# A relational graph layer on one core: one-hots of tails in one instruction, steps reordered, the first split of W on VectorE

**Profile.** How to read it: one execution, slowest core, us unless ns; L and a number is a source line. 1 busy time by engine, 2 the same in 40 slices (tenths; PEclk the granted TensorE clock), 3 DMA queues, 4 the chain that set the end, 5 groups by cost and what they waited for, 6 DMA issues and landing times.

```text
span 439.2 us, 8773 instructions
## 1 busy us (share of the span) xinstructions
PE 428.7 (98%) x2510; PEld 238.9 (54%) x2510; DVE 323.8 (74%) x706; ACT 212.0 (48%) x453; POOL 225.7 (51%) x209
## 2 busy tenths in 40 slices
PE   8999999999999999998999999999999999999995
PEld 5445554555455455545665665565565566566544
DVE  4998889888989997787847766676774776765144
ACT  5477767776776557133523522432352352153433
POOL 5147667666762003925539726744852973675200
PEclk9999999999999999999999999999999999999999
DMA  8844232233123327213302322312031141921011
GB/s 277 290 73 110 96 123 39 107 98 121 47 100 104 119 46 154 33 28 64 107 17 45 120 31 39 110 30 51 17 112 29 41 126 17 157 30 31 15 46 73
DMA packets 38037, 35.96 MB, mean 82 GB/s; under 512 B 30335, under 2 KB 30716, under 8 KB 35950
## 3 DMA queue, kind: packets, MB, share of 16 engines
q1 hardware_dynamic: 32942, 30.66, 27.9%
q10 hardware_dynamic: 2592, 4.72, 3.6%
q0 software_dynamic: 2464, 0.11, 0.5%
HBM read 27.54 MB, written 1.38 MB: 66 GB/s over the span
## 4 chain that ended last, share of the span: by engine, by line
PE 87%; DVE 9%; issue 2%; DVEq 1%; ACT 1%
PE bank L1175 30%; PE bank L1335 28%; PE bank L1311 13%; DVE oh L1022 7%; PE bank L1359 5%; PE bank L1216 5%; PE bank L1196 2%; PE bank L1239 2%; PE bank L1247 1%; PE bank L1185 1%; DVE t L959 1%; PE bank L1203 1%; DVE oh L1017 1%; DVE acc L940 0%; ACT acc L670 0%
## 5 line engine op out<-in xcount | busy, mean ns | idle before, releaser
L1335 PE MATMUL bank<-Hb 128*128 (+1 forms) x700 | 164.7, 379 | 0.0
L1175 PE MATMUL bank<-whl,XT 128*128 128x512 f16 x600 | 141.7, 378 | 0.0
L1335 PEld LDWEIGHTS bank<-Hb 128*128 128x128 f16 x700 | 68.2, 98 | 65.2
L1022 DVE TENSOR_SCALAR oh<-iota,edges 128x210 f16<-128x210 f16 x240 | 99.1, 481 | 0.0
L565 POOL DMA_INDIRECT table<-code_i,table_at x76 | 75.7, 996 | 43.7 <-issue 43.7
L1175 PEld LDWEIGHTS bank<-whl,XT 128*128 128x128 f16 x600 | 56.5, 97 | 55.5
L491 POOL TENSOR_TENSOR Hb<-t,Hb 128x512 f32 (+1 forms) x30 | 34.7, 1156 | 94.1 <-ACT Hb L684 94.1
L684 ACT ACTIVATE Hb<-t 128x512 f32 (+1 forms) x30 | 18.9, 630 | 114.4 <-DVE t L959 59.5
L1017 DVE TENSOR_TENSOR oh<-iota,edges 128x768 f16<-128x768 f16 x40 | 48.8, 1219 | 29.1 <-PE bank L1216 29.1
L497 POOL TENSOR_TENSOR whl<-wf,whl 128x512 f16<-128x512 f32 x28 | 36.3, 1318 | 35.0 <-ACT whl L661 34.8
L1080 DVE TENSOR_TENSOR Hb<-bank,Hb 128x512 f16<-128x512 f32 x50 | 34.5, 691 | 14.6 <-ACT Hb L756 14.4
(11 more groups left out here) (112 smaller groups left out, 450.9 us busy)
## 6 DMA issues: line engine op xcount, KB each, us to landing
wf<-in_w_dram SPq DMA_DIRECT2D x16, 1024.0 KB
bias<-in_b_dram ACTq DMA_DIRECT2D x17, 256.0 KB, 3.3
table<-code_i,table_at POOLq DMA_INDIRECT x76
wf<-in_w_dram SPq DMA_DIRECT2D x2, 512.0 KB, 7.1
acc<-in_xt_dram SPq DMA_DIRECT2D x1, 1024.0 KB, 5.7
Hb<-in_x_dram SPq DMA_DIRECT2D x1, 1024.0 KB
out_dram<-Hb SPq DMA_DIRECT2D x4, 256.0 KB
Hb<-in_xt_dram SPq DMA_DIRECT2D x3, 320.0 KB, 5.0
```

The lines of the kernel that those rows point to most:

```text
L1022: last = v.tensor_scalar(oht[:, par, j, :], iota1[:, 0:TW], edges[:, 1, ds(c, 1)], None, ALU.is_equal)
L1175: last = nc.tensor.matmul(dest[:, :], XT[:, k, xh, m * P:(m + 1) * P], whl[:, wslot, wh, k * D:(k + 1) * D], start=(k, xh, wh) == mm[0] an ...
L1335: last = nc.tensor.matmul(bank[nb][:, :], lhs[:, kb, nb * P:(nb + 1) * P], Hb[:, ds(slots[d], 1), kb, hl, :].rearrange("p a d -> p (a d)") ...
```

**Old kernel.**

| | before |
|---|---|
| time, median of 3 runs | 440.88 us (440.31 to 440.9) |
| profiled execution: time, span | 440.94 us, 439.2 us |
| TensorE busy | 428.7 us (98%) |
| VectorE busy | 323.8 us (74%) |
| ScalarE busy | 212.0 us (48%) |
| GpSimd busy | 225.7 us (51%) |
| heads' one-hots, VectorE L1017 | 40 instructions, 48.8 us, mean 1219 ns |
| tails' one-hots, VectorE L1022 | 240 instructions, 99.1 us, mean 481 ns; median 267 ns, longest 1345 ns |
| chain that ended last | TensorE 87%, VectorE 9% |

**Task.**

```python
h_self = input @ W_self.T + b_self
H_all = jnp.einsum('rod,nd->rno', W_rel, input) + b_rel[:, None, :]      # W_rel: 16 x 512 x 512
msg_to_heads = H_all[rel, tails]
msg_to_tails = H_all[rel + R, heads]
agg = segment_sum(msg_to_heads, heads) + segment_sum(msg_to_tails, tails)
out = layernorm(x + relu(h_self + agg))
```

**Modification.** Four things. (1) In the relations after the seeded stage, the six one-hots of a unit's tails are one tensor_tensor of 128x1260 instead of six tensor_scalars of 128x210; the seeded stage keeps the six. (2) TensorE's list P2 has a1 after part 2 (was 4) and a2 after part 7 (was 9), h3 stays after part 8; VectorE gets an order of its own, DVE_STEPS, and ScalarE evicts unit 1 before it makes the t parts, and unit 2 before the next W. (3) The first high part of W_self is made by VectorE on a semaphore of its own, no longer by ScalarE. (4) 36 products of zeros instead of 40.

```diff
--- before.py
+++ after.py
@@ -69,7 +69,7 @@
 UPR = R * NB
 SEEDED = G2 * 2 * NB
 SEED_LEAD = 3
-WARM_UP = 40
+WARM_UP = 36
 
 
 
@@ -126,8 +126,11 @@
 
 
 
-P2 = [("a", 0), ("h", 0), None, ("h", 1), ("a", 1), None, ("h", 2), None, ("h", 3), ("a", 2), ("h", 4), None,
+P2 = [("a", 0), ("h", 0), ("a", 1), ("h", 1), None, None, ("h", 2), ("a", 2), ("h", 3), None, ("h", 4), None,
       ("a", 3), ("h", 5), None, ("h", 6), ("a", 4), None, ("h", 7), None]
+
+DVE_STEPS = [("h", 0), ("a", 0), ("h", 1), ("a", 1), ("h", 2), ("h", 3), ("a", 2), ("h", 4), ("h", 5), ("a", 3),
+             ("h", 6), ("h", 7), ("a", 4)]
 
 
 SORTED_AT = QUADS
@@ -280,6 +283,7 @@
         zeros_done = sem("zeros_done")
         x_hi = sem("x_hi")
         x_lo = sem("x_lo")
+        w_self_hi = sem("w_self_hi")
         w_hi = sem("w_hi")
         w_lo = sem("w_lo")
         w_sc = sem("w_sc")
@@ -614,7 +618,6 @@
 
             act.wait_ge(x_first, 16)
             x_high(0, 0, FIRST_X)
-            w_self_high(0)
             act.wait_ge(x_in[0], 16)
             x_high(0, FIRST_X, NP)
             for k in range(1, KD):
@@ -775,12 +778,12 @@
                     unit(0)
                     late_bias(rnd, k, odd)
                     late_high(rnd, k, odd, 0)
+                    unit(1)
                     for j in range(4):
                         t_high(rnd, k, odd, j)
-                    unit(1)
                     late_high(rnd, k, odd, 1)
+                    unit(2)
                     next_w((0, 1))
-                    unit(2)
                     next_w((2, 3))
                     unit(3)
                     late_high(rnd, k, odd, 2)
@@ -857,13 +860,19 @@
 
             def x_low(k):
 
-                dve.wait_ge(x_hi, 2 * k + 2 + (k == 0))
+                dve.wait_ge(x_hi, 2 * k + 1 + (k == 0))
                 v.scalar_tensor_tensor(XT[:, k, 1, :], x_stage[:, k, :], X_SCALE, XT[:, k, 0, :],
                                        ALU.mult, ALU.subtract).then_inc(x_lo, 1)
 
             def w_self_low(k):
 
-                dve.wait_ge(x_hi, 2 * k + 2 + (k > 0))
+                if k == 0:
+
+                    dve.wait_ge(ws_in[0], 16)
+                    v.tensor_scalar(whl[:, 1, 0, 0:D], wf[:, 1, 0:D], W_SCALE, None, ALU.mult).then_inc(w_self_hi, 1)
+                    dve.wait_ge(w_self_hi, 1)
+                else:
+                    dve.wait_ge(x_hi, 2 * k + 2)
                 v.scalar_tensor_tensor(whl[:, 1, 1, k * D:(k + 1) * D], wf[:, 1, k * D:(k + 1) * D], W_SCALE,
                                        whl[:, 1, 0, k * D:(k + 1) * D], ALU.mult, ALU.subtract)\
                     .then_inc(x_lo, 1)
@@ -1010,16 +1019,21 @@
                                            code[:, j:j + 1], ALU.is_equal, ALU.mult)
                 last.then_inc(placed_done, 1)
 
-            def one_hots(U, u_local, par):
+            def one_hots(U, u_local, par, one_by_one=False):
 
                 dve.wait_ge(a_mm, U * 2 + 1)
                 T = TS * CAP_T
                 v.tensor_tensor(ohh[:, par, :, :], iota1[:, 0:P].unsqueeze(1).to_broadcast([P, T, P]),
                                 edges[:, 0, ds(u_local * T, T)].unsqueeze(2).to_broadcast([P, T, P]),
                                 ALU.is_equal)
-                for j in range(T):
-                    c = u_local * T + j
-                    last = v.tensor_scalar(oht[:, par, j, :], iota1[:, 0:TW], edges[:, 1, ds(c, 1)], None,
+                if one_by_one:
+                    for j in range(T):
+                        c = u_local * T + j
+                        last = v.tensor_scalar(oht[:, par, j, :], iota1[:, 0:TW], edges[:, 1, ds(c, 1)], None,
+                                               ALU.is_equal)
+                else:
+                    last = v.tensor_tensor(oht[:, par, :, :], iota1[:, 0:TW].unsqueeze(1).to_broadcast([P, T, TW]),
+                                           edges[:, 1, ds(u_local * T, T)].unsqueeze(2).to_broadcast([P, T, TW]),
                                            ALU.is_equal)
                 last.then_inc(a_oh, 1)
 
@@ -1087,7 +1101,7 @@
                     if n == SORTED_AT:
                         take_sorted(rnd)
                     if n in HOT_AT:
-                        one_hots(rnd * UPR + HOT_AT[n], HOT_AT[n], HOT_AT[n] % 2)
+                        one_hots(rnd * UPR + HOT_AT[n], HOT_AT[n], HOT_AT[n] % 2, one_by_one=True)
                     if n == SORTED_AT - 1:
                         count_rounds(rnd)
 
@@ -1095,7 +1109,7 @@
 
                     u = (i + 1) * NB
                     up = (1 + par) % 2
-                    for what, j in filter(None, P2):
+                    for what, j in DVE_STEPS:
                         if what == "a":
                             if j + 2 < NB + ahead:
                                 one_hots(rnd * UPR + u + j + 2, u + j + 2, (up + j) % 2)
@@ -1188,11 +1202,15 @@
 
             for k in range(KD - 1):
                 for low, (xh, wh) in enumerate(((0, 0), (0, 1), (1, 0)) if k == 0 else ((0, 0), (1, 0), (0, 1))):
-                    pe.wait_ge(x_hi, 2 * k + 2 + (k > 0))
+                    if k == 0:
+                        pe.wait_ge(w_self_hi, 1)
+                        pe.wait_ge(x_hi, 1)
+                    else:
+                        pe.wait_ge(x_hi, 2 * k + 2)
                     pe.wait_ge(x_lo, 2 * k + low)
                     for m in range(NB):
                         if (k, low, m) == (0, 0, FIRST_X // P):
-                            pe.wait_ge(x_hi, 3)
+                            pe.wait_ge(x_hi, 2)
                         nc.tensor.matmul(bank[m][:, :], XT[:, k, xh, m * P:(m + 1) * P],
                                          whl[:, 1, wh, k * D:(k + 1) * D], start=(k, xh, wh) == (0, 0, 0),
                                          stop=False)
```

**Estimate beforehand.** TensorE was taken to set the pace in the fill before about 20 us and the six relations. Gains of 0.2 + 4.0 + 1.3 = 5.5 us, kept at 5.1, gave 435.8 us, range 434.3 to 438.4 us.

**Effect.** The edit saved 1.3% of the run time.

| | before | after |
|---|---|---|
| time, median of 4 executions | 440.81 us (440.31 to 440.9) | 435.07 us (434.72 to 435.2) |
| ratio, 95% interval | | 0.9871 (0.9854 to 0.9888) |
| profiled execution: time, span | 440.94, 439.2 us | 435.03, 432.9 us |
| VectorE busy | 323.8 us | 302.5 us |
| GpSimd busy | 225.7 us | 262.8 us |

The kernel became 5.74 us faster, 1.3%. In the later runs the kernel before took 440.3 us (13 executions) and 440.29 us (7); against these the gain is 5.2 us.

What follows compares the result with a forecast made beforehand.

Steps and rivals of the forecast that it cites:

- The opening: Fill before about 20 us: VectorE making W's part and 36 zeros start TensorE's products 0.4 us earlier, counted as 0.2 us.
- The relations: Relations between about 196 and 400 us: new order and one instruction for six tails gain 0.8 us in each of five.
- residual wait: At the relations' fourth step VectorE has only about 1 us to spare; the gain was lowered from 5.5 to 5.1 us.
- The first relation: First of six relations: waits on VectorE's result were 3.7 us in six, longest 1.5 us, so it gives 1.3 us.
- taking h0's result ahead of the one-hots: In the relations, VectorE takes h0 first and unit 1's products precede h1: the result is ready some 2 us early.
- the single instruction meets GpSimd once, not six times: In the relations, one instruction for six tails costs about 1.4 us by elements, but meets GpSimd only once.
- The way to the other side: Fused tails, 2.5 to 3 us beside GpSimd, delay h2's result over a microsecond per relation: 442.5 us; chance of slower 0.03.
- The sum: Whole kernel: 0.2 + 4.0 + 1.3 = 5.5 us gained, of which 5.1 us was kept.

**Why the prediction was right, and where its reason was not.**

The main cause of the outcome is that the one-hots of a unit's six tails are made by one instruction instead of six, so that VectorE meets GpSimd once and not six times. In the six relations that also make late products H, each in eight steps h0 to h7, VectorE must take (copy out) a step's result before TensorE may begin the next. Five periods of such relations took 184.83 us with nothing but the opening changed, 180.43 us with the single instruction and every order as it was, and 180.82 us with the whole change. So the single instruction gives all of the gain there. The new orders are worth something in the first relation alone: up to its h2 the single instruction made the way 0.5 us longer (185.38 instead of 184.84 us), and with the orders it is 183.50 us.

In measured times: before 440.81 us (440.3 us in later runs), opening alone 440.0 us, with the single instruction 437.74 us, with VectorE's new order as well 435.66 us, with TensorE's and ScalarE's orders too 435.07 us. With the new orders and six instructions it was 450.9 us, 10.6 us slower than before. The step from 437.74 to 435.07 us is more than the orders give: in the traces the relations became 1.5 us shorter. Part of the rest is chance of the executions, as two of the four with the old orders ran about 1 us longer at a lower mean clock (0.995).

- **The opening, forecast at 0.2 us: held.** Changed alone it took 440.0 us against 440.3 us, and the first product behind the opening started 0.30 us earlier. Most of the 0.95 us by which it started earlier in the trace after (18.63 instead of 19.58 us) is not the change: in the trace after, TensorE's products had their full pace by 5.83 us, in another execution of the same opening only at about 7.1 us, and with 40 zeros before the zeros were over. The Trainium skill, "TensorE: Matmul & The Clock Gate", section "What's actually happening", says that the same kernel shows different numbers of slow first products from run to run; these traces agree. The granted clock in the profile reads 1.00 in this stretch also where 512 columns take 0.42 us, the pace of 1.2 GHz, so here the rise is read from the distance of the products.
- **The relations, forecast at 0.8 us for each of five: the size held.** Five periods went from 184.80 to 180.82 us, 0.80 us each, the residual wait below included; without it they would have given 0.87 us each, as the single instruction in the old orders did.
- **The first relation, forecast at 1.3 us: held, and by the cause that was named.** From the first product behind the opening to the first h2 the time went from 184.84 to 183.50 us, 1.34 us. Here it is VectorE's order that does it: 185.38 us with the old orders and the single instruction, 183.20 us with VectorE's order alone on top.
- **That taking h0's result ahead of the one-hots is what brings the 0.8 us per relation: wrong.** The prediction gave the gain to the new order ("the new order takes h0 first ... the result is then ready some 2 us early") and treated the single instruction as a help. With the single instruction in the old order the one-hots were over in time for the take, and five periods took 180.43 us, 0.4 us less than with the whole change. VectorE's order removes only the wait of 2.0 us in the first relation, where VectorE comes late from its exchange with ScalarE over the low parts of x's sums.
- **What the prediction did not see: the order without the single instruction is a loss.** It moves the one-hots from ahead of h0's take to ahead of h1's, beside GpSimd's unbroken run of subtractions. Six tails took 6.84 us there instead of the 4.35 us of the old place, and h1's result came 2.43 us late in a typical relation (12.6 us in six). After four of the five waits of over 2 us TensorE's granted clock fell for some 4 us (to 0.56 after the first of them), which made the period about 1.6 us longer; after the fifth it stayed at 1.00.
- **That the single instruction meets GpSimd once, not six times: right, and it is the mechanism.** The same 1260 elements took 2.42 to 2.54 us in one instruction beside GpSimd, 4.59 us in three, 6.84 us in six; where GpSimd had nothing under way one took 1.46 us and six 1.18 us, so the single instruction is no faster in itself. Three tensor_tensors of two tails instead of one made the kernel 446.54 us, so it is the number of instructions and not their kind. The Trainium skill, "SBUF — State Buffer", section "SBUF: two separate sides", calls the port pair that the two engines share an exclusive lock: whichever starts first, a VectorE instruction (in a 2-port mode, or with two inputs in SBUF against a GpSimd instruction that reads SBUF) or a GpSimd instruction, has it for the whole instruction, and the other fully blocks. These times agree: tails went at 1.14 us each, the length of one GpSimd operation (4.49 us for four), and GpSimd's subtraction of 1.16 us took 2.20 us where the single instruction had begun first.
- **A residual wait at the fourth step (h3), where 1 us was to spare: held.** It shows in two of six relations: 0.04 us and a restart of 0.17 us at 278.32 us, and a restart of 0.16 us at 350.71 us. With TensorE's order as before it was 1.1 us in two waits.
- **The way to the other side, the single instruction holding up h2's result: did not come.** The prediction put the single instruction at 2.5 to 3 us beside GpSimd; it measured at most 2.54 us, and the take after it was in time.
- **The sum: close, in part by luck.** The parts measured 0.3, 3.98 and 1.34 us, 5.6 us of span. The prediction took 0.4 us off its 5.5 us for the residual wait, but that wait (0.37 us) is already inside the 3.98 us. What did take 0.4 us off is something it did not have: the time outside the profiled span grew from 1.7 to 2.1 us. That leaves 5.2 us, the distance of 435.07 us from the 440.3 us of the later runs; against the first four executions of the kernel before (440.81 us) it was 5.74 us.

**What to carry to other kernels.**

When VectorE works beside a busy GpSimd, count its instructions and not only its elements: here one instruction that is slower by itself (1.46 instead of 1.18 us undisturbed) took little more than a third of the time of six short ones (2.5 instead of 6.8 us). Price a reordering by what the moved work meets in its new place; this one brought the time from 437.74 to 435.07 us with the single instruction, and from 440.0 to 450.9 us with six. And when a change has several parts, the sum can be right with the credit in the wrong place: try each part alone before carrying it elsewhere.

**What the runs showed that was not expected.**

- With the new orders and six instructions TensorE's granted clock fell to 0.56 after a wait of 2.43 us, in a stage in which it had been busy without a gap. Three of the four other waits of 2.2 to 2.5 us were followed by a fall too, one was not. Waits of 0.5 us, and one of 1.5 us, in the kernel before were not followed by a fall, nor was the single wait of 2.0 us in the profiled execution with the single instruction and the old orders. Two of that kernel's four executions had a mean clock of 0.995 and spans of 436.1 and 436.5 us, the other two 0.998 and 0.999 and 435.1 and 435.2 us. That this 1 us is such a fall after the 2.0 us wait is not shown: the trace is that of one of the shorter two.
- The time outside the profiled span grew with the single instruction, from about 1.7 us (440.3 against 438.6 us) to 2.1 us (435.03 against 432.9 us). It was 2.1 to 2.2 us in all four kernels that have it, and 1.7 to 1.8 us with three or six. The cause is open.
